# Attention and routed feed-forward on one core: all eight score products of a step ahead of the next pair's projections

## The diff under test

The second four score products move from behind the projections of the next pair to directly behind the first four, with their wait for them. The score products, the projections and all other engines' programs stay as they are.

```diff
@@ -1205,6 +1205,8 @@
                     wait(pe, "score_set", p)
 
                     scores(b, late=0).then_inc(s("score_half"), 1)
+                    wait(pe, "score_half", p + 1)
+                    scores(b, late=1).then_inc(s("score_done"), 1)
                 p = n
                 if live(p):
                     b = par
@@ -1219,10 +1221,6 @@
                         pe.wait_ge(s("wrT_set"), 1)
                     wait(pe, "attn_set", n - 3)
                     mm(k_ps, wT[:, 1, :], tokT_sb[:, b, 1], start=True, stop=True).then_inc(s("k_done"), 1)
-                p = n - 1
-                if live(p):
-                    wait(pe, "score_half", p + 1)
-                    scores((par - 1) % 2, late=1).then_inc(s("score_done"), 1)
                 p = n - 3
                 if live(p):
                     b = (par - 3) % 2
```

## What the kernel has to compute

```python
def xattn(query, key, value, spatial_bias, directional_bias, pad, attn_mask, ...):
    q, k, v = (heads(t @ W.T + b) for ...)                  # B=64, H=16, T=S=64, D=8
    scores = einsum('bhtd,bhsd->bhts', q, k) * D ** -0.5 + attn_mask
    scores = where(pad, -inf, scores) + spatial_bias + directional_bias
    out = einsum('bhts,bhsd->bhtd', softmax(scores), v)
    return out.transpose(0, 2, 1, 3).reshape(B, T, E) @ Wo.T + bo

x = x + tanh(g_xattn) * xattn(layernorm(x), ctx, ctx, fside, fside, mask, fside_SxS, ...)
x = x + tanh(g_ffn) * ffn(layernorm(x), ...)                # 8 experts, argmax routing, 128 -> 512 -> 128
```

## Where the time went without the edit

| what | value |
|---|---|
| time, median of 3 runs | 332.31 us (331.93 to 334.13) |
| the profiled execution: time, span | 331.62 us, 330.0 us |
| TensorE matmul busy | 288.9 us, 88% |
| VectorE busy | 269.1 us, 82% |
| ScalarE busy | 190.9 us, 58% |
| GpSimd busy | 213.0 us, 65% |
| mean granted TensorE clock | 0.967 of full speed |

### Its profile

One profiled execution on the slowest core, in us unless ns is written; L12 is line 12 of the kernel. 1 busy time (PEld: TensorE's weight loads), 2 busy tenths in 40 slices (PEclk: granted clock), 3 DMA queues, 4 the chain that ended last, 5 costly groups with the idle time before them and its releaser, 6 DMA issues. The chain is left out here.

```text
span 330.0 us, 11573 instructions
## 1 busy us (share of the span) xinstructions
PE 288.9 (88%) x3635; PEld 228.0 (69%) x3635; DVE 269.1 (82%) x850; ACT 190.9 (58%) x613; POOL 213.0 (65%) x352
## 2 busy tenths in 40 slices
PE   1588779999999999999999998767699999999990
PEld 0345446787777777777777776655489999998980
DVE  6478999999999999999999999678567777777750
ACT  0534447787878878788777775574244444444420
POOL 7537855768788888888888788555114444444442
PEclk9989979999999999999999999997879999999997
DMA  6998467796886978858476670001322222222200
GB/s 150 178 153 225 90 126 133 122 174 112 163 171 140 170 155 164 176 108 137 83 142 104 115 120 14 19 17 37 94 59 63 70 62 63 64 61 69 61 17 0
DMA packets 89417, 34.50 MB, mean 105 GB/s; under 512 B 70600, under 2 KB 86362, under 8 KB 89360
## 3 DMA queue, kind: packets, MB, share of 16 engines
q1 hardware_dynamic: 85152, 28.43, 45.6%
q0 software_dynamic: 2336, 4.47, 4.6%
q10 hardware_dynamic: 1872, 0.87, 1.2%
HBM read 28.80 MB, written 5.41 MB: 104 GB/s over the span
## 5 line engine op out<-in xcount | busy, mean ns | idle before, releaser
L476 POOL TENSOR_TENSOR bias_m<-bias_in,ffn_tiles 128x1024 f32<-128x1024 f32 x32 | 75.7, 2364 | 5.7 <-DMA bias_in<-in_fside_Bx16xSxS_dram 5.0
L517 POOL DMA_INDIRECT out_dram<-ffn_tiles,tile_in x39 | 38.0, 973 | 52.2 <-DVE ffn_tiles L1061 49.7
L1098 PE MATMUL score_ps<-kblk,qT 32*64 32x256 f32 x512 | 43.9, 413 | 7.8 <-DVE score L817 7.7
L1166 PE MATMUL scoreT_ps<-ident,score 128*128 128x128 f32 x256 | 47.2, 278 | 0.5 <-issue 0.4
L1347 PE MATMUL bank<-w2T,ffn_tiles 128*128 x312 | 45.4, 289 | 0.0
L1168 PE MATMUL scoreT_ps<-maxT,pick 128*128 128x128 bf16 x256 | 45.4, 219 | 0.0
L465 POOL DMA_INDIRECT routed_rows<-row_out,dest x32 | 33.1, 1034 | 18.8 <-issue 16.0
L1347 PEld LDWEIGHTS bank<-w2T,ffn_tiles 128*128 128x128 f32 x312 | 38.0, 192 | 2.6
L840 DVE TENSOR_REDUCE negmax<-score 128x16 f32<-128x1024 f32 x32 | 38.7, 1210 | 0.2 <-issue 0.2
L817 DVE SCALAR_TENSOR_TENSOR score<-bias_m,score_ps 128x1024 f32<-128x1024 f32 x32 | 38.6, 1207 | 0.1
L1166 PEld LDWEIGHTS scoreT_ps<-ident,score 128*128 128x128 f32 x256 | 36.1, 141 | 3.6 <-issue 0.8
(11 more groups left out here) (214 smaller groups left out, 788.5 us busy)
## 6 DMA issues: line engine op xcount, KB each, us to landing
bias_in<-in_fside_Bx16xSxS_dram SPq DMA_DIRECT2D x64, 256.0 KB, 4.6
tile_in<-routed_rows SPq DMA_DIRECT2D x39, 68.0 KB, 1.8
ctx_in<-in_ctx_dram SPq DMA_DIRECT2D x32, 64.0 KB, 4.2
w1raw<-in_L_ffn_W_dram SPq DMA_DIRECT2D x8, 256.0 KB, 4.1
w2raw<-in_L_ffn_W_dram SPq DMA_DIRECT2D x8, 256.0 KB, 4.0
out_dram<-ffn_tiles,tile_in POOLq DMA_INDIRECT x39, 2.3
x_all<-in_x_dram SPq DMA_DIRECT2D x2, 256.0 KB, 4.5
ffn_tiles<-in_mask_BxS_bf_dram ACTq DMA_DIRECT2D x1, 512.0 KB, 5.6
```

The lines of the kernel that those rows point to most:

```text
L476: nc.gpsimd.tensor_tensor(bias_m[:, b], bias_in[:, b], masks[:, p:p + 1, :].to_broadcast([P, H, T]), ALU.add).then_inc(s("bias_masked"), 1)
L517: nc.gpsimd.indirect_dma_start(out=out_rows, out_offset=bass.IndirectOffsetOnAxis(ap=tile_in[:, buf, W_ID:W_ID + 1].bitcast(U32), axis=0), ...
L1098: last = mm(score_ps[tok, odd, G * low:G * low + G, :], qT[r, b, tok], kblk[r, b, :, tok], start=True, stop=True)
L1166: mm(o, score[:, b, 2 * r:2 * r + 2, :].rearrange("p h s -> p (h s)"), ident[:], is_transpose=True, start=True, stop=False, skip_group_che ...
```

## Expected

The prediction took VectorE to set the pitch before and ScalarE's chain from q to oU after; 0.44 us more in 25 to 28 full steps, 11 to 12 us, gave 343.5 us, range 338.5 to 349.

## Timing with the edit

New time over old: 1.0495, so slower.

The kernel after takes 349.34 us (median of 4 runs, 347.67 to 351.75); run beside the kernel before, the ratio is 1.0495 (95% interval 1.0452 to 1.0538), slower. In the profiled executions the span grew from 330.0 to 347.2 us.

The account below looks back on a forecast made before the run.

Parts of the forecast that it names:

- The cycle: From one transposition of oU to the next, through scores, q and ScalarE's chain: 6.41 us with the change, 5.66 without.
- the inserted half: On TensorE, the second four scores and their wait, put ahead of q: q, v and k some 0.75 us later.
- the last one, the sum: Over the loop: 0.44 us above the mean pitch of 5.97 us, in 25 to 28 full steps, 11 to 12 us.
- VectorE sets the pitch of the kernel before: In the step before, kblk's end releases the transposes of oU, 0.07 us ahead; pitch 5.85 us, ScalarE 0.1 us behind.
- For VectorE the late k is harmless: On VectorE: the scores finish earlier, and kblk, starting in its turn, still gets k in time, some 0.75 us later.

## Review

### Why the time came out as it did

The measured time, 349.34 us against 332.31, has one main cause: with all eight score products in one piece ahead of them, the projections q and v come 0.75 us later (one half of the scores with its wait for the other half), and ScalarE's work of the step hangs on them in series: qT (q with its bias), the copies of v into vblk, two row copies, and oU (the copy of the products with v), for which TensorE's next transposes (L1137) wait. In the trace after, TensorE stands 0.6 us a step ahead of these transposes, where it stood 0.2, and the plain steps, those without filling or draining of the pipeline, went from 5.84 to 6.39 us. Two runs show it from either side. With q and v alone moved back ahead of the eight, and nothing else, 11.6 of the 17 us returned (337.76 us). With TensorE's order left as changed and only two small copies of ScalarE taken out of the series, the plain step became shorter by 0.42 us (6.39 to 5.97), just what those copies take in the series, and the kernel took 342.02 us.

**The cycle was forecast rightly, with its terms.** The prediction built a cycle from one transposition of oU to the next: TensorE to the scores, the inserted half, q, then qT, vblk and the row copies on ScalarE, oU, and back. It put the inserted half at 0.75 us; in the trace after, the second four start 156.78 - 156.03 = 0.75 us behind the first. It put the cycle at 6.41 us; in the trace after, two such transpositions stand 159.94 - 153.53 = 6.41 us apart.

**The step that was mis-sized is the last one, the sum.** The prediction set the cycle against the mean time of a step over the whole loop before, 5.97 us, and multiplied the difference, 0.44 us, by 25 to 28 steps: 11 to 12 us, 343.5 us. That mean has the slow filling of the pipeline in it. The plain steps before ran at 5.84 us, near the 5.85 that the prediction itself had read from one step, and they lost 0.56 us each: 22 steps, 12.3 us. That this is close to the 11 to 12 us of the forecast is luck: too small a loss times too many such steps. The filling, for which the sum had no term of its own, lost another 4.2 us (51.8 to 56.0 us for the first eight intervals). So the loss was 17 us where 11 were forecast, and 349.34 us lies at the very end of the range, 349 (by the ratio to the kernel before it is 348.8). How the 4.2 us of the filling arise is not settled. They go in part with the place of q and v: the first plain step began at 71.66 us before and at 76.03 after, at 73.81 with q and v alone ahead of the eight, and at 70.91 with all eight behind the projections.

**"VectorE sets the pitch of the kernel before" was half of it.** VectorE's last operation of a step, kblk (L918, k laid out for the scores), did release TensorE's transposes, 0.07 us ahead of them. But VectorE was held up itself: a 128x8 operation, L898, took 0.77 us at 157.20 and ended 0.03 us behind GpSimd's large addition, which ran from 155.57 to 157.94. In the kernel after, where GpSimd's addition is over by then in all steps but one, all 32 of them take 0.19 to 0.24 us. And GpSimd's own sequence, 5.85 us long, waited for no other engine; it stood only for 0.57 us ahead of its indirect DMA. With GpSimd's power, 0.72 us a step, replaced by a multiplication of 0.20 us, the plain step went from 5.84 to 5.74 us and GpSimd began to wait: GpSimd had set the pace, by little, with the other engines close behind. (That run as a whole was slower, 336.01 us, above all because its filling took 5.6 us longer.) The Trainium skill, "SBUF — State Buffer", section "Who interferes with whom", states that a VectorE instruction with two SBUF inputs contends with a GpSimd instruction that reads SBUF, that the ports they share are an exclusive lock, and that the order of issue decides who blocks. The trace agrees: L898 has two inputs in SBUF and came second, and its 0.77 us against 0.19 us end with GpSimd's instruction.

**"For VectorE the late k is harmless" holds for the time, not as it was put.** The prediction said that kblk still gets k in time. It does not: VectorE waits 0.28 us for k in a plain step, and 18.3 us over the whole kernel, where it had waited 5.9. In the plain step it costs nothing, because kblk still ends at 159.09, 0.85 us before oU lets the transposes start. The run with q and v ahead and k still behind the eight confirms it: 0.38 us of wait for k, and a step of 6.00 us in place of 6.39.

**The wait between the two fours is not the cause by itself.** TensorE stands 0.54 us there in every plain step. With the same piece and the same wait behind the projections the kernel took 330.15 us, ratio 0.9922 (0.9892 to 0.9952) to the kernel before, with plain steps of 5.83 us. In these runs the piece lengthens the step where q and v queue behind it. There the 0.54 us are part of the 0.75 by which q comes later; no run took the wait out alone, so its share of the loss stays open.

### What to carry to other kernels

In a software pipeline the place of a product in an engine's order is priced by what hangs on it: follow each result round its cycle (here q to ScalarE's queue, to oU, back to TensorE), and compare the lengthened cycle with the pitch, not the busy shares; ScalarE was the least busy engine, at 58%, and set the time. Take the pitch from the plain steps and count the filling by itself, since a mean over the loop hides 0.13 us a step here. Products that feed a long serial chain on another engine, as q and v do here, go first; those whose consumer has slack, as the second half of the scores, go behind.

### What the runs showed of the hardware beside this

A small VectorE operation with both inputs in SBUF (128x8, 0.19 us) took a median of 0.38 us and up to 1.06 us in the kernel before, and a median of 0.20 us after. In the kernel before 22 of its 32 runs fell into one of GpSimd's 128x1024 additions, and each of these ended 0.02 to 0.04 us behind that addition. In the filling of the kernel with GpSimd's power replaced, four score products took 1.13 us after 4.33 us without work on TensorE; the granted clock from 39 to 43 us was 0.50 of full speed, the lower of its two levels (1.2 GHz). In the kernel before the same products took 0.66 us after 2.44 us without work, with full speed granted (2.4 GHz) from 33 to 38 us.
